# A two-layer graph network on one core: edge lists unpacked in ten instructions per step instead of twelve, the first runs unpacked earlier, part of the row statistics and of the row scaling moved between engines, out-degree counts summed ahead

**Profiler page.** How to read it: one execution, slowest core, us unless ns; L and a number is a source line. 1 busy time by engine, 2 the same in 40 slices (tenths; PEclk the granted TensorE clock), 3 DMA queues, 4 the chain that set the end, 5 groups by cost and what they waited for, 6 DMA issues and landing times.

```text
span 975.2 us, 21134 instructions
## 1 busy us (share of the span) xinstructions
PE 848.3 (87%) x8908; PEld 754.0 (77%) x8908; DVE 805.4 (83%) x1177; ACT 516.9 (53%) x1055; POOL 70.5 (7%) x71
## 2 busy tenths in 40 slices
PE   1244689999999999999999999899999999999993
PEld 1133578888888888888888888788898888988882
DVE  4989999999999999999999993186677666776666
ACT  5786267888888888787888886111111111111110
POOL 5670100101001010000000000000000000000000
PEclk9999889999999999999999999999999999999997
DMA  6432304634335543344433330557766677666740
GB/s 140 111 98 108 143 20 184 238 146 163 138 143 224 200 162 146 143 162 200 184 147 139 143 138 12 128 196 275 274 241 242 249 277 282 235 247 245 274 164 12
DMA packets 38739, 169.99 MB, mean 174 GB/s; under 512 B 8156, under 2 KB 21667, under 8 KB 35696
## 3 DMA queue, kind: packets, MB, share of 16 engines
q1 hardware_dynamic: 32332, 160.84, 43.6%
q0 software_dynamic: 6000, 6.48, 2.7%
q10 hardware_dynamic: 308, 1.28, 0.5%
HBM read 88.52 MB, written 80.00 MB: 173 GB/s over the span
## 4 chain that ended last, share of the span: by engine, by line
PE 46%; DVE 41%; ACT 7%; DMA 3%; issue 2%; SPq 0%; DVEq 0%
PE ps L1209 25%; DVE work L692 14%; DVE work L699 11%; PE ps L1087 8%; PE ps L1076 4%; DVE work L705 4%; ACT ring L880 3%; PE ps L1175 2%; PE ps L1176 2%; ACT junk L892 1%; DMA tab<-dst 1%; PE ps L1180 1%; PE ps L1179 1%; ACT junk L953 1%; DVE pst L716 1%
## 5 line engine op out<-in xcount | busy, mean ns | idle before, releaser
L1076 PE MATMUL ps<-work 128*128 128x106 f16 x3125 | 430.6, 216 | 69.4 <-ACT ring L880 57.9
L1087 PE MATMUL ps<-ring,tab 125*128 125x250 f16 x2500 | 418.7, 274 | 3.1 <-DVE tab L677 2.5
L880 ACT ACTIVATE ring<-ps 128x848 f16<-128x848 f32 x375 | 329.6, 882 | 89.1 <-PE ps L1076 83.2
L1076 PEld LDWEIGHTS ps<-work 128*128 128x128 f16 x3125 | 288.1, 101 | 91.4 <-ACT ring L880 59.2
L1209 PE MATMUL ps<-ring,tab 125*128 125x250 f16 (+1 forms) x2500 | 276.8, 269 | 0.0
L1087 PEld LDWEIGHTS ps<-ring,tab 125*128 125x128 f16 x2500 | 245.5, 99 | 28.9 <-DVE tab L677 2.7
L1209 PEld LDWEIGHTS ps<-ring,tab 125*128 125x128 f16 (+1 forms) x2500 | 242.4, 97 | 28.6
L692 DVE TENSOR_TENSOR work<-iota_lo,mch 128x3150 f16<-128x3150 f16 x125 | 226.3, 1810 | 9.9 <-ACT mch_s L864 4.9
L699 DVE TENSOR_TENSOR work<-iota_w,mch 128x1250 f16<-128x1250 f16 x250 | 193.9, 818 | 0.0
L777 DVE TENSOR_TENSOR work<-work,ring 125x3250 f16<-125x3250 f16 (+1 forms) x92 | 161.8, 1780 | 0.0
L1031 ACT ACTIVATE raw<-ps,bg 128x250 f32<-128x250 f32 x50 | 20.7, 467 | 176.1 <-PE ps L1176 176.1
(11 more groups left out here) (156 smaller groups left out, 607.6 us busy)
## 6 DMA issues: line engine op xcount, KB each, us to landing
adjacency<-ring SPq DMA_DIRECT2D x23, 2937.5 KB
ring<-adjacency SPq DMA_DIRECT2D x46, 812.5 KB, 6.3
ring<-adjacency SPq DMA_DIRECT2D x46, 750.0 KB, 9.1
adjacency<-ring SPq DMA_DIRECT2D x23, 183.1 KB
h_turned<-hst SPq DMA_DIRECT2D x25, 125.0 KB, 2.0
raw<-h_turned SPq DMA_DIRECT2D x25, 125.0 KB, 2.1
out<-x_sb SPq DMA_DIRECT2D x25, 125.0 KB
x_sb<-x SPq DMA_DIRECT2D x3, 560.0 KB
```

What stands on the lines that cost most here:

```text
L880: act.activation(to(x * 2 * u, 2, x), ps[:, s:s + 2, 0:x * SLOTS].rearrange("p b (x h) -> p h b x", h=SLOTS), ACT.Copy).then_inc(sem("evac ...
L1076: last = pe.matmul(ps[:, 2 * (u % 2) + i // BANKW, o:o + WCOLS], lohot[:, s, k, :], combo[:, s, k, :], start=True, stop=True)
L1087: mm = pe.matmul(psD[c % 2], tabv[0][P, h, s, :], adj[c % 2][P, h, :], start=i == 0, stop=i == 2 * BLOCKS - 1)
```

**Starting point.**

| | us |
|---|---|
| median of 3 runs | 977.11 (976.65 to 979.45) |
| the profiled execution | 977.03 |
| its span in the profile | 975.2 |
| busy: PE, DVE, ACT, POOL | 848.3, 805.4, 516.9, 70.5 |
| mean granted TensorE clock | 0.984 of full speed |

**Computes.**

```python
edge_index = jnp.stack([src, dst])
h = jnp.maximum(_layernorm(x, axis=-1), 0.0)
x = x + _L0_gnn_ref(h, src, dst, L0_gnn_W, L0_gnn_b)     # feat = h * deg**-0.5; sum feat[src] by dst; relu; @ W.T + b
h = jnp.maximum(_layernorm(x, axis=-1), 0.0)
x = x + _L1_gnn_ref(h, edge_index, edge_type_9, 6250, ...)
# msg = h[src] @ W_msg.T + b_msg + edge_embed[type]; sum msg by dst; GRU cell of the sums and h
```

**Change tried.**

1. `unpack_steps` has four steps and ten instructions. The quotient is rounded by writing it at 1025 and above in half precision (one instruction for two), the difference of destination and source digits is taken first (`t_n`, `t_k`, two-input instructions on half-precision data) and then multiplied and added to the source or the type. The iota rows are offset to match. The wait for `turned` stands before the first step.
2. `vector_prepare`: the first search goes before `split_bias`, the second search before the unpacking of chunk 0, which stands before the weights' bounds; the rest of `scale_weights` moves behind the first batch of one-hots, and PE's small product for it from the preparation into chunk 0.
3. The last fifth of x's row sums and squares goes from ACT (`row_sums`, `row_squares`) to DVE (`row_stats`, BN_STATS and BN_AGGR), and ACT copies the fields of chunk 1 after unit 8.
4. `ON_ACT` is 3: blocks 20 to 29 are scaled on ACT, not on DVE, and ACT does blocks 10 to 29 in fives behind the first four evacuations of chunk 1, not ahead of them.
5. In layer 1 DVE adds one part more than before in each of the iterations 20 to 23, so that the last part is added in iteration 23; two folds stand before the gates of chunk 23, the third before its state, the comparison before its output.

```diff
-            ch.did(v.tensor_scalar(t_q, e_src, 1.0 / BLOCKS, 0.5 / BLOCKS - 0.5, ALU.mult, ALU.add))
-            ch.did(v.tensor_tensor(t_d, e_dst, spread(thr[P, g:g + n], [LO, n, EDGES_MAX]), ALU.subtract))
+            positive(v, sem("turned"), g + n - FRING)
+
+            ch.did(v.tensor_scalar(f_lo, e_src, 1.0 / BLOCKS, KEY + 0.5 / BLOCKS - 0.5, ALU.mult, ALU.add))
             ch.did(v.tensor_scalar(t_t, e_typ, 0.0, float(TYPES - 1), ALU.max, ALU.min))
+            ch.did(v.tensor_tensor(t_d, e_dst, spread(thr_key[P, g:g + n], [LO, n, EDGES_MAX]), ALU.subtract))
             done = ch.k
             yield
             ch.wait_to(done)
-            positive(v, sem("turned"), g + n - FRING)
-            ch.did(v.tensor_scalar(f_lo, t_q, MAGIC, MAGIC, ALU.add, ALU.subtract))
-            ch.did(v.tensor_scalar(t_d, t_d, -1.0, float(WIN), ALU.max, ALU.min))
-            ch.did(v.tensor_scalar(t_a, t_t, float(TB), None, ALU.is_ge))
+            ch.did(v.tensor_scalar(f_ta, t_t, 1.0 / TB, KEY - 1.0 / TB, ALU.mult, ALU.add))
+            ch.did(v.tensor_scalar(t_c, t_d, KEY - 1.0, float(KEY + WIN), ALU.max, ALU.min))
             done = ch.k
             yield
             ch.wait_to(done)
-            ch.did(v.scalar_tensor_tensor(t_q, f_lo, -float(BLOCKS), e_src, ALU.mult, ALU.add))
-            ch.did(v.scalar_tensor_tensor(f_ta, t_t, float(2 * TB), t_a, ALU.is_ge, ALU.add))
...
+            ch.did(v.tensor_tensor(t_n, t_c, f_lo, ALU.subtract))
+            ch.did(v.tensor_tensor(t_k, t_c, f_ta, ALU.subtract))
...
-            ch.did(v.scalar_tensor_tensor(f_col, t_d, float(SLOTS), t_q, ALU.mult, ALU.add))
-            ch.did(v.scalar_tensor_tensor(t_t, f_ta, -float(TB), t_t, ALU.mult, ALU.add))
-            done = ch.k
-            yield
-            ch.wait_to(done)
-            v.scalar_tensor_tensor(f_small, t_d, float(TB), t_t, ALU.mult, ALU.add).then_inc(sem("fields"), n)
+            ch.did(v.scalar_tensor_tensor(f_col, t_n, float(BLOCKS), e_src, ALU.mult, ALU.add))
+            v.scalar_tensor_tensor(f_small, t_k, float(TB), t_t, ALU.mult, ALU.add).then_inc(sem("fields"), n)
             yield
@@ vector_prepare
             v.wait_ge(sem("consts"), 1)
+            search_runs(v, ch, 0)
             split_bias(v, ch)
-            search_runs(v, ch, 0)
-            scale_weights(v, ch)
+            search_runs(v, ch, 1)
             unpack(v, ch, 0, 1)
-            search_runs(v, ch, 1)
+            weight_bounds(v, ch)
...
+        def row_stats(v, ch, k):
+
+            v.wait_ge(sem(f"x_in{k}"), 32)
+            for b in range(XB):
+                ch.did(v.bn_stats(xst[P, b, :], x_sb[P, k * XB + b, :]))
+            ch.wait()
+            for b in range(XB):
+                ch.did(v.bn_aggr(xmv[P, b, :], xst[P, b, :]))
+            ch.wait()
+            at = slice(k * XB, (k + 1) * XB)
+            v.tensor_scalar(nmean[P, at], xmv[P, :, 0], -1.0, None, ALU.mult).then_inc(sem("stats0"), 1)
+            v.tensor_scalar(xvar[P, at], xmv[P, :, 1], float(D), None, ALU.mult).then_inc(sem("stats0"), 1)
@@ onehots
-                iota_lo[:, 0:even].rearrange("p (n t) -> p n t", t=2).unsqueeze(1)
+                iota_row[:, 0:even].rearrange("p (n t) -> p n t", t=2).unsqueeze(1)
@@ vector_build
+                        if b == 0:
+                            scale_weights(v, ch)
...
+                            row_stats(v, ch, XP - 1)
                             scale_rows(v, ch)
-                            rows_vector(v, ch, 2)
@@ vector_layer1
+            for m in range(1, last):
+
+                to = 4 * (m + 1) + max(0, m + 5 - last)
+                parts = [divmod(i, 4) for i in range(counted, to)]
+                counted = to
+                add_counts(v, *parts[0])
+                add_counts(v, *parts[1])
                 post1_gate_vector(v, ch, m - 1)
-                add_counts(v, m, 2)
+                add_counts(v, *parts[2])
                 post1_state_vector(v, ch, m - 1)
-                add_counts(v, m, 3)
+                add_counts(v, *parts[3])
                 post1_out_vector(v, m - 1)
+                for part in parts[4:]:
+                    add_counts(v, *part)
             v.wait_ge(sem("added"), 4 * CHUNKS)
+            fold_counts(v, ch, 124, 126)
+            fold_counts(v, ch, 62, 64)
+            post1_gate_vector(v, ch, last - 1)
+            fold_counts(v, ch, 32, 32)
+            post1_state_vector(v, ch, last - 1)
+            compare_degrees(v, ch)
+            post1_out_vector(v, last - 1)
             post1_gate_vector(v, ch, last)
+            post1_state_vector(v, ch, last)
@@ scalar_main
-                    for b in range(ON_ACT * TBATCH):
+                    for b in range(TBATCH):
                         scaled_row(act, b)
...
+                    if c == 1 and u < ON_ACT_UNITS:
+                        for b in range(TBATCH + ROWS_UNIT * u, TBATCH + ROWS_UNIT * (u + 1)):
+                            scaled_row(act, b)
-                    if c == 0 and u == 10:
+                    if c == 0 and u == 8:
                         for _ in steps:
                             pass
```

102 lines of the change are left out of this document (55 added, 47 removed).

**Effect.** Run time went down by 1.2%.

The changed kernel takes **965.03 us** (median of 4 runs, 964.85 to 966.33) against 976.88 us (4 runs, 975.86 to 979.45) for the one before: ratio 0.9878, 95% interval 0.9862 to 0.9894. The forecast was 961.8, its range 956.5 to 967.5. The profiled execution took 964.85 us with a span of 962.7; before's own were 977.03 and 975.2.

The account below looks back on a forecast made before the run. DVE was taken to bound preparation and most of the build, PE the end of the build and layer 1. From 977.03 us, 3.4 (start, chunks 0 and 1), 5.4 (chunks 2 to 19) and 6.4 (end) gave 961.8, range 956.5 to 967.5.

Parts of the forecast that it names:

- Start, forecast 2.4: Preparation: unpacking begins at 23.9 instead of 25.89, first one-hots at about 28.6 instead of 31.01; gain 2.4 us.
- Chunks 0 and 1, forecast 1.0: DVE's chain in chunks 0 and 1: scaling and statistics added, wait, unpacking and row scaling saved; gain 1.0 us.
- Rival 2: Chunk 1: ACT's rows come late, the spare 0.4 us becomes a stall of 3; 964.8 us; chance 0.07.
- Chunks 2 to 19, forecast 5.4: Six groups of three chunks: shorter unpacking on DVE gains 0.9 us per group, 5.4 in all; bounds 1.8 to 9.6.
- The prices: Unpacking in chunks 2 to 19: `f_lo` 665 ns, two-input half-precision instructions 360 ns; 1.1 us less DVE work per group.
- of its 0.5 some 0.2 is lost to PE: Third chunk of each group: the removed fifth step saves 0.5 us, some 0.2 lost because PE already held DVE.
- Rival 1: Build: PE, ScalarE and DVE wait in turns, only 0.3 us per group passes, 1.8 for 5.4; 965.4 us; chance 0.12.
- The prediction's own sign: Build: the prediction counts as wrong where three chunks still take over 62 us; 61.5 expected between chunks 5 and 8.
- Chunks 20 to 24: End of the build: PE's rate, 20.0 us per chunk, covers DVE's savings; gain nothing.
- Layer 1 and the end, forecast 6.4: Counts and comparison finish before the last gates, taken at 958.3 instead of 964.66; gain 6.4 us, bounds 4.5 and 6.5.
- Rivals 3 to 6: End gains nothing, 968.2 (0.03); more gain, 957 (0.06); one-hots lose packed rate, 1162 (0.03); second program, over 4,000 us (0.01).

Follow-up runs that it names:

- end_alone: Kernel before with only the change's counting parts, folds and degree comparison at the end (`vector_layer1`, `fold_counts`, `compare_degrees`): 969.85 us, ratio 0.9926.
- before_norm: Kernel before, old unpacking, with the norm put ahead of an unpacking step in a chunk's last batch: 973.55 us, ratio 0.9958.
- before_h1: Kernel before, old unpacking, with ScalarE's h1 one evacuation later and what follows it later too: 973.77 us, ratio 0.9962.
- start_alone: Kernel before with only the change's new start and chunks 0 and 1, old unpacking and old end: 975.2 us, ratio 0.9977.
- sums_back: Changed kernel with the norm ahead of the unpacking step, plus x's last fifth of row sums and squares back on ScalarE: 955.61 us, ratio 0.9783.
- scale_early: Changed kernel with the norm ahead of the unpacking step, plus weight bounds before the second search and weight scaling before the first one-hots: 964.46 us, ratio 0.9866.
- the run made to provoke a long one: Changed kernel with the norm ahead of the unpacking step, plus weight scaling after chunk 0's second batch of one-hots instead of its first: 960.07 us (one run).
- the norm first: Changed kernel with the norm's two instructions ahead of the unpacking step that falls to a chunk's last batch: 959.55 us, ratio 0.9826.

**Why the prediction was right, and where it was wrong.**

**Start, forecast 2.4: held, 3.5 in this profile.** Unpacking now waits for the second search's candidates (22.02) and begins at 22.95, not at 23.9; the run had landed by 22.45, so the landing that I took over from the earlier trace rows was 1.4 us late for this trace. The traces with the old start begin their one-hots at 28.85 to 31.01, those with the whole new start at 27.42 to 27.71 (apart from the scales moved early). The mean of the old ones that keep the old unpacking too (before, end_alone, before_norm, before_h1) is 30.1, against which the gain is 2.6. So about 1 us of the 3.5 is where the transfers of the two profiled executions happened to land, and no merit of the forecast.

**Chunks 0 and 1, forecast 1.0: held, 1.25** (0.82 and 0.43). Four of its named pieces are in the trace: the scaling at + 3.5, the wait of 3.33 gone, statistics at 3.0 for 3.4, a wait of 0.41 for 0.5. The gain is the shorter unpacking's, as the sum had it: the moved parts with the old unpacking made the two chunks 0.46 us longer (start_alone). Rival 2 did not happen. Chunk 2 was forecast for about 112 and came at 110.79.

**Chunks 2 to 19, forecast 5.4: this is the step that failed.** It gave 2.3 (375.6 to 373.3 us). The prices were right: `f_lo` 0.72 right behind one-hots and 0.67 behind another instruction (at 106.7 us), the two-input differences 0.34 to 0.36 (0.46 right behind one-hots), and the work removed 1.07 us a group for a forecast of 1.1. Wrong was the sentence "of its 0.5 some 0.2 is lost to PE": 0.6 to 0.7 were lost, some 0.3 of it in the third chunk, and as much again in the second, where the forecast had nothing lost. I had compared a group of three chunks with three times PE's 20.0 and found room for 2.4 us. But the chunk in which the fifth step stood already took 20.1, and PE in it was as late as the norm ahead of it made it. Rival 1, with 0.3 us a group, named the mechanism and almost the size (0.38); I gave it 0.12 because the trace showed just one wait of 0.33 us. By the starts that batch was 0.60 late, and before's group was 0.5 us above DVE's own work (62.4 against 61.9). The short wait was the visible end of a loop whose other waits stood on ScalarE and PE: in the same 62 us of before ScalarE waited 2.0 us for the norm, PE and its weight loads 5.0 us for ScalarE's evacuations. The prediction's own sign, over 62 us for three chunks, was missed by 0.03: a group took 61.97. What the Trainium skill, VectorE: DVE Perf Modes, What auto-detection actually checks, made of `f_lo` came true in its price, 0.67 to 0.72 and not 0.48.

**Chunks 20 to 24: nothing, as forecast**, 80.38 in both. Only the runs show that this rate too had 0.4 us in it for an earlier norm.

**Layer 1 and the end, forecast 6.4: 6.7 from PE's last gates on.** The first part of the last adjacency was waited for, 1.5 us for its transfer at 927, but the gates behind it still waited 0.8 us for ScalarE; the last part was added by 937.6, and DVE was ahead of the last gates. Layer 1 ahead of them was 0.9 us longer than before. All of it lies between the last norm and the first gates; the periods from gates to gates behind that are 13.5 us in both. There PE waits for the transfer that brings h back turned, before and after:
```profile
633.45 1.17 PE L1175 MATMUL ps<-raw,wih_sb 128*128 128x250 f32 x2 [3.61 <-DMA raw<-h_turned]
```
```profile
627.22 1.17 PE L1219 MATMUL ps<-raw,wih_sb 128*128 128x250 f32 x2 [4.47 <-DMA raw<-h_turned]
```
Over the fourteen traces this wait lies between 3.2 and 4.7 us and the stretch between 341.2 and 343.1, without regard to which edits are in (sums_back and scale_early lose another 1.7 us at the second gates). Why the transfer lands earlier or later, no run shows.

Against the two profiles: 3.55 + 1.25 + 2.3 - 0.9 + 6.7 = 12.9 us at DVE's last instruction, of which 12.2 are in the time. The forecast is 3.0 us below this execution: 3.1 from the groups, 0.9 from layer 1 and 0.7 from behind the last instruction, less 1.4 at the start and in chunks 0 and 1 and 0.3 at the end. So the total held with one term at less than half of its forecast, helped in part by the landing at the start.

Rivals 3 to 6 did not come: the end gained, the time was not near 957, the one-hots kept 1.80 us, no second program ran.

**What to carry to other kernels.**

Before an engine's saved work is counted as time, follow the loop that its results close: ask which instruction of it releases another engine, what is queued behind that one's wait, and whether it comes back to the first engine as a wait. Where the loop closes, the order inside the busy engine (two tiny instructions ahead of two long ones) or one place of slack in the engine that waits is worth more than the work saved: here 5.5 and 7.4 us against 4.4 to 4.9 for the short unpacking alone. A wait that looks short should be measured from start to start: the row said 0.33 us where the batch was 0.60 late. A period should be held against another engine's chunk by chunk, not as an average over several unlike ones.

**What was not expected of the hardware.**

- The first transfers land at times that differ from run to run: with the same instructions the embedding rows arrived between 17.86 and 19.71 us, and the first one-hots followed between 28.85 and 31.01. A gain of 1 us in the start can't be read from two profiles.
- An indirect gather's issue on GpSimd takes 1.21 us in most rows, up to 4.4 in others, and in four of the 700 of the fourteen traces 7.9 (end_alone and before_h1, near 120 us), 8.7 and 10.5 (both scale_early). The Trainium skill, SBUF — State Buffer, Who interferes with whom, says that a VectorE instruction with two inputs from SBUF contends with a GpSimd instruction that reads SBUF, and calls the contention an exclusive lock; it infers that the writing of DMA descriptors is not held up by such an instruction. The one-hots are such instructions of 0.5 to 1.9 us. Holds of that size would fit a lock as long as one of them, those of 4.4 us and more do not, and the run made to provoke a long one showed 2.31; no run shows what holds the issue.
- The same gather of candidates landed 3.3 to 4.5 us after its issue from 40 to 59 us with the norm first, and after 10.1 and 10.9 us beside the store of the first adjacency (scale_early).
- The first instruction right behind one-hots took longer than the same one elsewhere: 0.72 against 0.67 us (`f_lo`, there behind an instruction of 1.49 us) and 0.46 against 0.36 (the first difference, there behind a short one).
